# Rotary attention: one projection per query and key tile group, the partner rows from a partition shuffle

**Profile.** How to read it: one execution, slowest core, us unless ns; L and a number is a source line. 1 busy time by engine, 2 the same in 40 slices (tenths; PEclk the granted TensorE clock), 3 DMA queues, 4 the chain that set the end, 5 groups by cost and what they waited for, 6 DMA issues and landing times. The chain is left out here.

```text
span 2529.0 us, 47635 instructions
## 1 busy us (share of the span) xinstructions
PE 1997.3 (79%) x15352; PEld 1364.8 (54%) x15353; DVE 1273.0 (50%) x4266; ACT 1070.1 (42%) x1943; POOL 765.3 (30%) x836
## 2 busy tenths in 40 slices
PE   6999996999996986777069999998564699993840
PEld 3776774777775774555046666665333455551530
DVE  4666664666666974565232222222797333431128
ACT  2555553555552543333023333333676345441213
POOL 0000000000000111666535555554122034444642
PEclk9999998999998987777579999999777789886875
DMA  3111111111101203342111111110210322200225
GB/s 127 39 37 30 35 27 44 48 41 46 41 17 61 65 30 110 60 87 39 19 25 37 37 36 37 36 36 24 76 47 16 107 51 83 76 18 17 68 85 155
DMA packets 135774, 131.15 MB, mean 52 GB/s; under 512 B 79338, under 2 KB 89049, under 8 KB 135418
## 3 DMA queue, kind: packets, MB, share of 16 engines
q1 hardware_dynamic: 114428, 105.56, 15.5%
q0 software_dynamic: 18944, 20.13, 3.0%
q10 hardware_dynamic: 2304, 4.20, 0.4%
HBM read 61.71 MB, written 36.59 MB: 39 GB/s over the span
## 5 line engine op out<-in xcount | busy, mean ns | idle before, releaser
L2042 DVE COPY gated_y<-psum 128x128 f32<-128x128 f32 x136 | 39.7, 292 | 344.7 <-PE psum L1993 344.7
L2024 ACT ACTIVATE gated_hT<-psum 128x512 f32<-128x512 f32 x136 | 81.2, 597 | 292.1 <-PE psum L1983 292.1
L1941 POOL DMA_INDIRECT first_out<-gated_y,gated_ticket x136 | 138.4, 1018 | 158.6 <-DVE gated_y L2042 128.0
L1543 POOL DMA_INDIRECT second_in<-second_ticket,second_index x128 | 124.7, 974 | 146.6 <-DVE second_index L1533 106.4
L1977 PE MATMUL psum<-first_e_wg,gated_xT 128*128 x272 | 150.1, 634 | 15.3 <-ACT gated_xT L2016 7.5
L1934 POOL DMA_INDIRECT gated_xs<-first_rows,gated_ticket x136 | 138.7, 1020 | 72.3 <-issue 42.5
L1543 POOL DMA_INDIRECT first_in<-first_ticket,first_index x128 | 129.1, 1009 | 94.5 <-DVE first_index L1533 55.0
L1993 PE MATMUL psum<-first_e_wd,gated_hT 128*128 x1088 | 144.7, 276 | 0.9 <-DVE gated_y L2042 0.6
L1978 PE MATMUL psum<-first_e_wu,gated_xT 128*128 x272 | 139.8, 596 | 0.0
L244 POOL TENSOR_TENSOR rotary_norm_rstd<-rotary_norm_var,half 128x4 f32<-128x4 f32 x16 | 16.2, 1010 | 387.2 <-DVE rotary_norm_var L207 387.2
L1993 PEld LDWEIGHTS psum<-first_e_wd,gated_hT 128*128 128x128 f32 x1088 | 132.1, 192 | 1.9 <-issue 1.5
(11 more groups left out here) (417 smaller groups left out, 5028.2 us busy)
## 6 DMA issues: line engine op xcount, KB each, us to landing
first_rows<-X SPq DMA_DIRECT2D x16, 512.0 KB
recurrence_picks_rows<-first_out SPq DMA_DIRECT2D x16, 512.0 KB, 3.8
returned<-context_zeros SPq DMA_DIRECT2D x16, 512.0 KB, 5.9
last_rows<-returned SPq DMA_DIRECT2D x16, 512.0 KB, 4.4
strided_cT<-in_ctx_last SPq DMA_DIRECT2D x16, 320.0 KB, 3.3
rotary_xs<-in_x SPq DMA_DIRECT2D x16, 256.0 KB, 2.7
X<-in_x SPq DMA_DIRECT2D x1, 4096.0 KB, 14.8
rotary_kT<-rotary_k_flat SPq DMA_DIRECT2D x64, 64.0 KB, 1.9
```

Of the source, the lines that this page charges most:

```text
L1543: pool.indirect_dma_start(array, bass.IndirectOffsetOnAxis(ap=self.index[q][j][:, k, t:t + 1].bitcast(U32), axis=0), self.ticket[q][j][:, ...
L1941: pool.indirect_dma_start(returned, bass.IndirectOffsetOnAxis(ap=ticket[u % UNROLL][:, :].bitcast(U32), axis=0), y[u % 2][:, :], None, bou ...
L2024: act.activation(hT[(u - 1) % 2][:, :, :].rearrange("p k q -> p (k q)"), turn_bank[(u - 1) % 2], ACT.Copy)\
```

**Starting point.**

| what | value |
|---|---|
| median of three runs | 2531.16 us (2528.29 to 2535.82) |
| the profiled execution's own time | 2530.78 us |
| its span | 2529.0 us |
| PE busy over the span | 1997.3 us (79%) |
| DVE busy over the span | 1273.0 us (50%) |
| ACT busy over the span | 1070.1 us (42%) |
| maximum of the scores (DVE, 64 tiles of the rotary stage) | 78.1 us, 1221 ns each |
| copy of the turned probabilities (ACT, the same 64 tiles) | 65.5 us, 1023 ns each |

**Reference program.**

```python
def _rope(x, freqs):
    xr = x[..., ::2]
    xi = x[..., 1::2]
    cos = jnp.cos(freqs)
    sin = jnp.sin(freqs)
    yr = xr * cos - xi * sin
    yi = xr * sin + xi * cos
    return jnp.stack([yr, yi], axis=-1).reshape(x.shape)
...
scores = q k^T / sqrt(8), causal; softmax; times v; W_O; x + ...; layer norm
```

**Modification.** The swapped weights go away: one product each for keys and queries. VectorE multiplies that one product by cosine and by sine (the sign of the sine is moved to the other row of the pair), a partition shuffle exchanges the rows that belong together (the layout puts partners two partitions apart), and the sum follows. This work for the keys moves from the end of step 0 to step 1, behind the maximum of that step's tile; for the queries from the end of step 1 to step 2. The key blocks of step 2 move to step 3: two on ScalarE ahead of the exponential of tile four, and on VectorE one ahead of the heads' scaling and one behind it. The self-attention stage, which shares the function, keeps its order.

```diff
-W_NAMES = ["a_q", "a_qs", "a_k", "a_ks", "a_v", ...
+W_NAMES = ["a_q", "a_k", "a_v", ...
...
+            other = [sb(f"other{j}", [P, GC]) for j in range(2)]
...
+        PARTNER = [i ^ 2 for i in range(32)]
...
-                    one, two = ("s_q", "s_k") if part == "qk" else ("a_" + part, "a_" + part + "s")
-                    for i, weight in enumerate((one, two)):
+                    for i, weight in enumerate(("s_q", "s_k") if part == "qk" else ("a_" + part,)):
                         r = pe.matmul(buf[:, i, :], core.weight(weight), ...
...
   ScalarE:
                         if u % TG == 3 and g is not None:
+                            if rotary:
+                                block_diagonal(g, 1 - lane(u), G + u // TG, blocks_at(ACT_BLOCKS, 2))
                             block_diagonal(g, 1 - lane(u), G + u // TG, blocks_at(ACT_BLOCKS, 3))
                         if runs(G, u):
                             act.wait_ge(shifted, TILES * G + u + 1)
                             act.activation(prob[u % 2][:, :], ..., ACT.Exp)
-                        if u % TG == 2 and g is not None:
+                        if u % TG == 2 and g is not None and not rotary:
                             block_diagonal(g, 1 - lane(u), G + u // TG, blocks_at(ACT_BLOCKS, 2))
...
   VectorE, the rotation:
                         for i in range(2):
                             r = dve.tensor_tensor(rot[c + i][:, :].rearrange("p (b s) -> p b s", s=S),
-                                                  buf[:, i, :].rearrange("p (b s) -> p b s", s=S),
+                                                  buf[:, 0, :].rearrange("p (b s) -> p b s", s=S),
                                                   trig[:, c + i, :].unsqueeze(1).to_broadcast([P, BG, S]), ALU.mult)
                         r.then_inc(rotated, 1)
-                        dve.wait_ge(rotated, 2 * g + (1 if part == "k" else 2))
+                        nth = 2 * g + (0 if part == "k" else 1)
+                        dve.wait_ge(rotated, nth + 1)
+                        dve.sem_inc(swapping, 1)
+                        dve.stream_shuffle(other[c // 2][:, :], rot[c + 1][:, :], PARTNER).then_inc(swapped, 1)
+                        dve.wait_ge(swapped, nth + 1)
                         flat, ready, placed = ...
                         if not is_zero(g):
                             wait_placed(placed, j, G)
-                        dve.tensor_tensor(flat[:, :], rot[c][:, :], rot[c + 1][:, :], ALU.add).then_inc(ready, 1)
+                        dve.tensor_tensor(flat[:, :], rot[c][:, :], other[c // 2][:, :], ALU.add).then_inc(ready, 1)
...
   VectorE, the order in a step (behind the tile's maximum):
+                        if rotary and u % TG in (1, 2) and g is not None:
+                            w = u - 1
+                            queries_and_keys(part_after(w), g, 1 - lane(w), G + w // TG, buffer(part_after(w), w // TG + 1))
                         if u % TG == 3 and g is not None:
-                            block_diagonal(g, 1 - lane(u), G + u // TG, blocks_at(DVE_BLOCKS, 3))
+                            block_diagonal(g, 1 - lane(u), G + u // TG, blocks_at(DVE_BLOCKS, 2 if rotary else 3))
...
-                        if u % TG == 2 and g is not None:
-                            block_diagonal(g, 1 - lane(u), G + u // TG, blocks_at(DVE_BLOCKS, 2))
+                        if u % TG == (3 if rotary else 2) and g is not None:
+                            block_diagonal(g, 1 - lane(u), G + u // TG, blocks_at(DVE_BLOCKS, u % TG))
...
   VectorE, the end of a step:
-                        if part and g is not None:
+                        if part and g is not None and not rotary:
                             queries_and_keys(part, g, 1 - lane(u), G + u // TG, buffer(part, u // TG + 1))
```

More of the change, by code:

```diff
@@ L48 @@
 NOBODY = 1 << 20
-W_NAMES = ["a_q", "a_qs", "a_k", "a_ks", "a_v", "a_o", "s_q", "s_k", "s_v", "s_o", "c_q", "c_k", "c_v", "c_o",
+W_NAMES = ["a_q", "a_k", "a_v", "a_o", "s_q", "s_k", "s_v", "s_o", "c_q", "c_k", "c_v", "c_o",
            "x_q", "x_k", "x_v", "x_o"]
@@ L306, in head_attention @@
         rotated, q_ready, k_ready, v_ready = sem("rotated"), sem("q_ready"), sem("k_ready"), sem("v_ready")
+        swapping, swapped = sem("swapping"), sem("swapped")
         q_placed, k_placed = ([sem(f"{c}_placed{j}") for j in range(2)] for c in "qk")
@@ L2650, in lay_out @@
     kqv = a["L0_attn_W_KQV"]
-    swapped = np.arange(D) ^ 1
     wk, wq, wv = kqv[0:D], kqv[D:2 * D], kqv[2 * D:3 * D]
-    w = {"a_q": wq.T, "a_qs": wq[swapped].T, "a_k": wk.T, "a_ks": wk[swapped].T, "a_v": wv.T, "a_o": a["L0_attn_W_O"].T}
+    w = {"a_q": wq.T, "a_k": wk.T, "a_v": wv.T, "a_o": a["L0_attn_W_O"].T}
     for s, name in (("s", "L0_xattn_sa_w"), ("c", "L0_xattn_ca_w"), ("x", "L1_xattn_W")):
@@ L2660, in lay_out @@
     turns = np.arange(D).reshape(2, 2, QR).transpose(0, 2, 1).reshape(-1)
-    for n in ("a_q", "a_qs", "a_k", "a_ks", "s_q", "s_k"):
+    for n in ("a_q", "a_k", "s_q", "s_k"):
         w[n] = w[n][:, turns]
@@ L2676, in lay_out @@
     freq = np.arange(S, dtype=f32)[None, :] * inv[(np.arange(D) % DH) // 2][:, None]
-    cos, sin = np.cos(freq), np.sin(freq) * np.where(np.arange(D) % 2 == 0, -1.0, 1.0)[:, None]
+    cos, sin = np.cos(freq), np.sin(freq) * np.where(np.arange(D) % 2 == 0, 1.0, -1.0)[:, None]
     scale = DH ** -0.5
```

**After the run.** New time over old: 1.0163, so slower.

The changed kernel takes 2572.5 us (median of four runs, 2571.33 to 2574.57) against 2531.11 us (2528.29 to 2535.82): the ratio is 1.0163, with a 95% interval of 1.0145 to 1.018. It is 41 us slower; the prediction was 2551 us with a range of 2537 to 2565. The profiled execution has a span of 2571.5 us, 42.5 us over the one before.

A forecast was written before the change was run, and what follows sets the result against it. The prediction took TensorE to set the pace in the rotary stage, busy 59.71 of 60 us. A group at +1.45 us gave +22 over 15 groups, less about 2 at the start: 2551 us, range 2537 to 2565.

The forecast's parts named there:

- A halved projection gives back 0.65 us in step 0: Rotary stage, step 0: half the queries' pair saves 0.94 us, but scores wait for the exponential, so 0.65 us is gained.
- The queries' projection costs 0.6 net in step 1: Rotary stage, step 1: TensorE waits 1.6 us for the rotation, less 0.94 saved by the projection, about 0.6 us net loss.
- the values' waits 1.4 in step 2: Rotary stage, step 2: rotation ends 5.7 to 5.8 us behind the scores, so TensorE's values' projection waits about 1.4 us.
- Key blocks ahead of the exponential cost 0.1 in step 3: Rotary stage, step 3: two key blocks ahead of the exponential lose some 0.1 us.
- a group costs 1.45 us more, 22 over 15 groups: Rotary stage: -0.65 + 0.6 + 1.4 + 0.1 gives +1.45 us per group, +22 us over 15 groups.
- The start gives back 2 us: Start of the kernel: two products and two weight loads less give back about 2 us.
- Nothing outside the rotary stage moves: Stages outside the rotary stage: the prediction's sum had no term for any change there.
- The strongest way to the other side: Rotary stage: rotation ends before the next projection, 30 projections give back 0.65 us each, about 2511 us; chance of faster 0.12.

**Why the prediction was right in its direction and short in its size.**

The prediction gave 2551 us (2537 to 2565); 2572.5 was measured. It saw the way and the cause, and came close on the typical group, but its sum stopped at that group: it put everything outside the rotary stage at nothing, where 14 us were lost, and it counted no group at a lower clock, where some 5 us were lost.

The main cause of the measured outcome is the new wait of TensorE for the end of the rotation. TensorE's next projection needs a half of PSUM, the memory that it writes to. That half is given back only when shuffle and sum are done. It was given back with the sum in the kernel before, too, but there the sum was done before TensorE got to the projection; now it stands behind the next tile's maximum. In 300 us of the stage the queries' and values' projections waited 33.3 us (16.9 and 16.4) where they hadn't waited before, and the last scores of the stage start 28.6 us later than before (417.06 against 388.44). With that wait alone shortened, to the moment when the multiplications have read PSUM, the kernel took 2525.03 us, 47 us less than the changed kernel and 5 less than the kernel before. With the single projection and the shuffle kept, but the rotation put back ahead of the next maximum, it took 2531.5 us, no different from the kernel before (2530.32).

Point by point:

- *A halved projection gives back 0.65 us in step 0, not 0.94, since the scores then wait for the exponential.* Right in kind, and 0.76 us in size: the exponential is what the scores wait for.
- *The queries' projection costs 0.6 net in step 1, the values' waits 1.4 in step 2.* The mechanism was right, the second size too (1.43). The first was 0.8 to 0.9: the projection started 1.63 us later, as forecast, but a single product takes 1.12 us against 1.88 for the pair and so saved 0.76 there and not 0.94. The shuffle was put at 0.6 us and takes 0.73, with 0.15 between it and the multiplications.
- *Key blocks ahead of the exponential cost 0.1 in step 3.* They cost nothing there: the step takes 5.04 us before and after.
- *So a group costs 1.45 us more, 22 over 15 groups.* The eleven groups at full clock cost 1.51 each. That the sum comes so close is partly luck, as the three misses above (0.1 too little gained, 0.2 to 0.3 too little lost, 0.1 that didn't come) nearly cancel. Taken over all groups the step failed: in three groups TensorE, having waited 1.4 us for the rotation, went on at the 1.2 GHz level, the scores taking 2.08 us in place of 1.13. These groups cost 3.1 to 3.7 us, some 5 us in all beyond the 1.51.
- *The start gives back 2 us.* This term missed: up to the first scores 0.6 came back, and the first group, whose two waits were 2.2 and 1.7 us, lost 2.7 where 1.45 was counted.
- *Nothing outside the rotary stage moves* (the sum had no term for it). This was the costliest step to miss: 14 us net of the 42.5 lie outside that stage. The unchanged feed-forward stage became 11.8 us longer, most of it one gap of 8.7 us on VectorE, without a releaser, amid bulk transfers. When shuffles that do nothing were put at the start of the kernel before, to make VectorE's program longer, its feed-forward stage lost 9.7 us and the kernel 9.2. So a longer program on VectorE is enough for the loss; that the gap is a wait for instructions is read from the packets that arrive in it, and what makes VectorE wait for them there stays open. The self-attention stage, which follows the rotary stage, ran its first steps at the lower clock for longer and lost 2.4.

Fifteen groups at 1.51 us (22.6), 0.6 gained at the start, 1.2 more lost on the first group, some 5 for the clock and 14 outside the stage make up the 42.5 us between the spans.

The strongest way to the other side, a chain on VectorE that ends before TensorE reaches the projection, did not come in the changed kernel. With PSUM given back after the multiplications that way is open: they end 4.13 us behind the scores in the changed kernel, 0.33 us before TensorE gets to the projection, and with the earlier release no projection waited for a rotation from 60 to 360 us. The release was late, and not the arithmetic.

The Trainium skill, page "VectorE: DVE Perf Modes", section "The perf-mode tier table", gives about 2400 ns for a shuffle of 2048 elements; a quarter of it, an estimate, is 0.6 us, and the trace has 0.73 for 512 elements in each partition.

**What to carry to other kernels.**

Give a shared buffer back when its last reader has read it, and not when the result built from it is done: here one semaphore moved from the sum to the second multiplication turned a loss of 1.6% into a gain of 0.2%. Moving work behind another engine's milestone moves its release too, so ask who waits for that release before asking what the work costs. And a change that lengthens one engine's program can cost time in a stage that it doesn't touch: compare the stages, not only the changed one.

**What the runs showed of the hardware that was not expected.**

- Twelve shuffles with their counter steps at the start of VectorE's program, 1.9 us of work that put off the first scores by 0.5 us, made a stage that starts some 960 us later 9.7 us longer. A gap of 5.6 us on VectorE is the largest part of it; during the gap two packets of instructions arrived while the bulk queue took 72.2% of the DMA engines. The changed kernel, the same with the earlier release, the same with the old order and this one all show such a gap, at the same sum in the feed-forward stage (8.7, 6.0, 6.3 and 5.6 us); the kernel before shows 0.5 us at most. In each of the four VectorE goes on 1.9 to 2.0 us after the second packet has landed. The Trainium skill, page "Runtime: NRT & Kernel Launch", section "Instruction fetch mechanics", says that an engine fetches its program by a DMA queue of its own and that a taken branch to a part that isn't loaded makes it wait for a fetch. The packets in the gap agree with that, though the profile doesn't tell which engine they are for.
- Of 28 waits of 1.35 to 1.47 us for a rotation, all behind the first group, three were followed by a spell at the 1.2 GHz level (granted clock 0.50 from 166.4 to 168.4 us); the others were not. With the waits gone, no window of 60 us from 60 to 360 us fell below 1.00.
- A shuffle of 128x512 values takes 0.72 to 0.76 us, a sum of two such tiles 0.69, and each shuffle comes with a load of its mask (0.01 us).
